# The first two attention steps' score maxima placed between the projections of the second batch, in a Trainium2 transformer layer

**Trace summary.** The page is one execution under the profiler, slowest core; times in us unless marked ns, Lnnn a source line. Parts: engine busy times, 40 slices in busy tenths (PEclk is TensorE's granted clock), DMA queues, the critical chain, the costliest instruction groups (busy, mean ns, idle before and its releaser), DMA issues.

```text
span 1156.0 us, 22835 instructions
## 1 busy us (share of the span) xinstructions
PE 1087.2 (94%) x8224; PEld 766.8 (66%) x8224; DVE 791.1 (68%) x1873; ACT 515.6 (45%) x919; POOL 110.8 (10%) x211
## 2 busy tenths in 40 slices
PE   7999869999999999999989899999999999999996
PEld 5788634555555555555445688887888788888885
DVE  5555578898888888888982655647564665646444
ACT  4122106777777777777765432332313231233220
POOL 1235410000000000000000100100010000000001
PEclk9999967999999999999989899999999999999999
DMA  6786644434443433334656210012001020000000
GB/s 240 233 254 219 190 143 120 108 78 81 80 86 79 84 77 76 75 76 80 170 154 196 61 67 1 1 56 77 14 1 55 1 91 1 1 1 37 0 0 36
DMA packets 60310, 98.20 MB, mean 85 GB/s; under 512 B 9536, under 2 KB 26432, under 8 KB 60224
## 3 DMA queue, kind: packets, MB, share of 16 engines
q1 hardware_dynamic: 60224, 97.02, 31.3%
HBM read 58.46 MB, written 38.01 MB: 83 GB/s over the span
## 4 chain that ended last, share of the span: by engine, by line
PE 84%; DVE 6%; ACT 4%; DMA 2%; SPq 2%; issue 1%; POOL 1%; ACTq 0%; POOLq 0%; DVEq 0%
PE psum L1120 51%; PE psum L1219 13%; PE psum L1187 10%; PE psum L1173 7%; ACT probs L732 3%; PE psum L1196 2%; DVE psum L905 1%; DMA qk_parts<-rot_lo 1%; SPq L398 1%; DVE row_max L901 1%; PE psum L1310 1%; DMA sum_recip<-recip 1%; DVE res L1014 0%; DMA x_raw<-xT 0%; DVE x_lo L833 0%
## 5 line engine op out<-in xcount | busy, mean ns | idle before, releaser
L732 ACT ACTIVATE probs<-psum 128x512 f32<-128x512 f32 x576 | 312.6, 595 | 135.3 <-PE psum L1196 88.7
L905 DVE CUSTOM_DVE_ANT_0 psum<-psum,later 128x512 f32<-128x512 f32 (+3 forms) x512 | 240.5, 517 | 54.4 <-PE psum L1173 50.6
L1187 PE MATMUL psum<-q_st,k_st 50*128 50x512 f32 (+3 forms) x768 | 157.8, 429 | 27.6 <-ACT probs L732 25.8
L1219 PE MATMUL psum<-probs,v_pair 128*32 128x256 f32 (+1 forms) x2816 | 174.0, 351 | 0.0
L1173 PE MATMUL psum<-k_st,q_st 48*128 48x512 f32 (+3 forms) x768 | 153.4, 427 | 11.2 <-DVE row_max L905 5.9
L901 DVE TENSOR_REDUCE row_max<-psum 128x2 f32<-128x1024 f32 x128 | 156.4, 1222 | 6.0 <-PE psum L1173 1.9
L997 DVE TENSOR_TENSOR hid<-psum,hid 128x512 f32<-128x512 f32 x56 | 38.7, 691 | 152.0 <-PE psum L1120 152.0
L1187 PEld LDWEIGHTS psum<-q_st,k_st 50*128 50x128 f32 x768 | 73.6, 188 | 84.8 <-ACT probs L732 74.7
L783 ACT ACTIVATE hid<-psum 128x512 f32<-128x512 f32 x56 | 33.5, 598 | 206.9 <-PE psum L1120 189.1
L1173 PEld LDWEIGHTS psum<-k_st,q_st 48*128 48x128 f32 x768 | 73.6, 192 | 74.7 <-DVE row_max L905 41.0
L1219 PEld LDWEIGHTS psum<-probs,v_pair 128*32 128x32 f32 x2816 | 79.7, 110 | 50.6 <-ACT probs L732 14.5
(11 more groups left out here) (109 smaller groups left out, 1568.0 us busy)
## 6 DMA issues: line engine op xcount, KB each, us to landing
qk_parts<-rot_hi SPq DMA_DIRECT2D x32, 512.0 KB, 5.2
q_st<-qk_parts SPq DMA_DIRECT2D x64, 192.0 KB, 4.4
k_st<-qk_parts SPq DMA_DIRECT2D x64, 192.0 KB, 4.8
qk_parts<-rot_lo SPq DMA_DIRECT2D x16, 512.0 KB, 5.7
attn_raw<-o_sb SPq DMA_DIRECT2D x64, 128.0 KB, 2.5
q_st<-m_turn SPq DMA_DIRECT2D x256, 2.0 KB
recip<-sum_recip SPq DMA_DIRECT2D x16, 256.0 KB
attn<-attn_raw SPq DMA_DIRECT2D x16, 256.0 KB
```

The costliest lines, as they stand in the source:

```text
L732: nc.scalar.activation(probs[:, n, :], st_ps[n % ST_RING], ACT.Exp, scale=SCALE)\
L905: ins = nc.vector.tensor_tensor_reduce(scores[:, h, 0:w], scores[:, h, 0:w], later[:, BLK - w:], 1.0, 2 * MASKED, ALU.add, ALU.max, own[:, ...
L1187: mm = nc.tensor.matmul(to[h], k_st[s][rows, kb * P:(kb + 1) * P], q_st[s][rows, q0 * P:(q0 + blocks) * P], start=True, stop=not cut)
L1219: mm = nc.tensor.matmul(o_ps[rows:rows + 2 * HD, cols:cols + count * P].rearrange("r (q x) -> r q x", x=P), v_pair[j % 2][:, kb, h, :], we ...
```

**Timings so far.**

| what | value |
|---|---|
| median of 3 runs | 1158.69 us |
| profiled execution, its time / its span | 1157.76 us / 1156.0 us |
| PE busy | 1087.2 us (94%) |
| DVE busy | 791.1 us (68%) |
| ACT busy | 515.6 us (45%) |
| POOL busy | 110.8 us (10%) |
| DMA | 98.20 MB, mean 85 GB/s |
| chain that ended last | PE 84%, DVE 6%, ACT 4%, DMA 2% |

**Reference program.**

```python
# x: (2, 1024, 512) f32; 32 heads of 16; wq, wk, wv, wo: (512, 512); gate_w, up_w: (1792, 512); down_w: (512, 1792)
def rotary_pos_emb(x):                       # x0, x1: even and odd elements of a head
    out = stack([x0 * cos - x1 * sin, x0 * sin + x1 * cos], axis=-1)
def attention_fwd(x, wq, wk, wv, wo, n_heads=32):
    xq, xk, xv = (x @ wq.T), (x @ wk.T), (x @ wv.T)          # each (B, T, heads, 16)
    xq, xk = rotary_pos_emb(xq), rotary_pos_emb(xk)
    scores = einsum('bqhd,bkhd->bhqk', xq, xk) * 16 ** -0.5
    scores = where(causal, scores, -1e30)
    return einsum('bhqk,bkhd->bqhd', softmax(scores), xv).reshape(B, T, C) @ wo.T
x = layernorm(x + attention_fwd(x, wq, wk, wv, wo))
nx = x * rsqrt(mean(x * x) + 1e-5) * ln_w
x = layernorm(x + (silu(nx @ gate_w.T) * (nx @ up_w.T)) @ down_w.T)
```

**Change tried.** All 24 events of maxima of steps 0 and 1 move into the projections of blocks 2 and 3 (the second batch). On TensorE each group of these blocks is now followed by its tile of v, and the places a and b (after each half of the group), c and d (after each half of the v tile) hold an event each, by the table `LEAD`. These events use one set of two banks (`lead_ps`), where steps before used two sets in turn. On VectorE the rotary work of a group is done one group later, its four products ahead of event a and its two sums behind it. The first two slots are loaded at the start of block 2 and the other two at the start of block 3, so the constants, masks and small tiles are made earlier and the small tiles get memory of their own. `rot_hi` and `rot_lo` lie past `probs`. ScalarE waits for the last `rot_lo` before its first exponential, and the attention loop starts at step 2.

```diff
 EVENTS = len(MAX_UNITS)
-MASKS_MADE = 5 + 1 + 8
+MASKS_MADE = 3 + 1 + 2 * 4
+
+
+LEAD_STEPS = 2
+LEAD = {NBLK - 2: ("", "bcd", "bcd", "abcd"), NBLK - 1: ("abcd", "abcd", "abcd", "ab")}
...
+        O_AT = fixed.at
         o_sb = [fixed(f"o_sb{r}", [P, BLK]) for r in range(2)]
...
+        row_max = [fixed(f"row_max{r}", [P, 2, 2, QB]) for r in range(2)]
+        neg_max = fixed("neg_max", [P, 2, QB])
...
         rot = [a(f"rot{r}", [P, 2, BLK]) for r in range(2)]
+        a.at = max(a.at, PROBS_AT + P_RING * BLK * 4)
         rot_hi = [a(f"rot_hi{r}", [P, 2, BLK], F32R) for r in range(2)]
...
+        d_lo.append(Place(nc, O_AT)("d_lo1", [P, DIM], F32R))
...
+        lead_ps = psum[:, 6:8, :]
         st_ps = bank[4:4 + ST_RING]
         o_ps = bank[7]
...
+            def load_x(tb):
+                sp.wait_ge(x_lo_done, KT * (tb - 1))
+                sp.dma_start(x_raw[tb % 2][:], xT_tiles[:, :, tb * BLK:(tb + 1) * BLK]).then_inc(x_in[tb % 2], 16)
             for tb in range(NBLK):
-                if 1 <= tb < NBLK - 1:
-
-                    sp.wait_ge(x_lo_done, KT * tb)
-                    sp.dma_start(x_raw[(tb + 1) % 2][:], xT_tiles[:, :, (tb + 1) * BLK:(tb + 2) * BLK])\
-                        .then_inc(x_in[(tb + 1) % 2], 16)
+                if tb == 1:
+                    load_x(2)
+                if tb == NBLK - 2:
+                    all_stored(SEQ // BLK)
+                    load(0, 0)
+                    load(1, 1)
+                if tb == NBLK - 1:
+                    load(2, 2)
+                    load(3, 3)
                 cols = slice(tb * BLK % SEQ, tb * BLK % SEQ + BLK)
                 for g in range(4):
+                    if tb == 1 and g == 2:
+                        load_x(3)
                     if tb == NBLK - 1 and g == 1:
-
-                        all_stored(SEQ // BLK)
-                        load(0, 0)
-                        load(1, 1)
+                        place_maxima(0, 0)
...
-                if not isinstance(t, int) or t >= 1:
+                if not isinstance(t, int) or t >= SLOTS - 1:
-                if not isinstance(t, int) or t >= 1:
+                if not isinstance(t, int) or t >= LEAD_STEPS:
...
+            sp.wait_ge(v_done, NBLK * ST)
+            for t in range(LEAD_STEPS, SLOTS):
+                step(t, t)
+                for k in range((t - LEAD_STEPS) * 2, (t - LEAD_STEPS) * 2 + 2):
+                    sp.dma_start(gate_sb[:, k, :], by_tile(gateT)[:, k, :]).then_inc(ffn_w_in, 16)
             all_stored(NBLK)
-            for t in range(SLOTS):
-                step(t, t)
...
+            pool.wait_ge(small_made, MASKS_MADE)
+            rotated_lo(0, 0)
+            pool.wait_ge(w_lo_done, 2 * KT + 1)
+            stack_constants(range(SLOTS - 1))
+            pool.wait_ge(stack_const, 2 * (SLOTS - 1))
+            rotated_lo(0, 1)
+            pool.wait_ge(x_lo_done, KT * (NBLK - 1))
+            stack_constants([SLOTS - 1])
+            pool.wait_ge(stack_const, 2 * SLOTS)
+            rotated_lo(1, 0)
+            negated(0, 0)
+            rotated_lo(1, 1)
+            pool.wait_ge(x_lo_done, KT * NBLK)
+            for r in range(2):
+                make(nc.gpsimd.memset(v_pair[r][:], 1.0))
+            pool.wait_ge(small_made, MASKS_MADE + 2)
+            pool.wait_ge(v_free, 2 + NBLK * ST)
...
+            def rotated_hi(tb, g):
+                act.wait_ge(rot_done, tb * 4 + g + 1)
+                act.wait_ge(qk_stored[g % 2], tb * 96 + g // 2 * 48 + 1)
+                nc.scalar.copy(rot_hi[g % 2][:], rot[g % 2][:]).then_inc(rot_hi_done, 1)
...
+                    if g == 0:
+            x_hi_of(NBLK - 1)
+            for tb in range(NBLK - 2, NBLK):
+                for g in range(4):
+                    v_out(tb, g)
+                    rotated_hi(tb, g)
+
+            act.wait_ge(rot_lo_done, 4 * NBLK)
...
+            def maxima(t, e):
+                if e == 1 and t >= 1:
+                    join(t - 1)
+                qb, c, w = MAX_UNITS[e]
+                src = lead_ps if t < LEAD_STEPS else max_ps[e % MAX_SETS]
+                own = row_max[t % 2]
+                dve.wait_ge(max_scores, t * EVENTS + e + 1)
...
+            x_lo_of(NBLK - 1, range(KT))
+            dve.wait_ge(small_made, MASKS_MADE)
+            behind = None
+            for tb in range(NBLK - 2, NBLK):
+                for g in range(4):
+                    places = LEAD[tb][g]
+                    if behind:
+                        rotary_terms(*behind)
+                    lead(places[:places.count("a")])
+                    if behind:
+                        rotary_sums(*behind)
+                    lead(places[places.count("a"):])
+                    behind = tb, g
+            rotary_terms(*behind)
+            rotary_sums(*behind)
...
+            dve.wait_ge(o_stored[0], 16 * STEPS)
...
+                if t < LEAD_STEPS:
+                    to = lead_ps
+                    at_least(pe, max_taken, t * EVENTS + e)
+                else:
+                    to = max_ps[e % MAX_SETS]
+                    if t == LEAD_STEPS and e < MAX_SETS:
+                        pe.wait_ge(proj_free, 2 + 4 * NBLK - MAX_SETS + e + 1)
+                    else:
+                        pe.wait_ge(max_taken, t * EVENTS + e + 1 - MAX_SETS)
...
+                        if t == LEAD_STEPS and own == 0:
+                            pe.wait_ge(v_free, 2 + NBLK * ST)
+                        if t == LEAD_STEPS and own == 1:
+                            pe.wait_ge(max_taken, LEAD_STEPS * EVENTS)
+                        st_scores_of(before, before, own)
...
             pe.wait_ge(small_made, MASKS_MADE)
-            step(0, 0, late=False, between=rest_of_v)
-            step(1, 1, late=False)
-            pe.wait_ge(v_free, 2 + NBLK * ST)
-            for t in range(2, STEPS):
-                step(t, t)
+            for tb in range(NBLK - 2, NBLK):
+                n, j = tb // 2, tb % 2
+                for g in range(4):
+                    places = LEAD[tb][g]
+                    for half in range(2):
+                        project_half(n, j, g, half)
+                        lead("ab"[half:half + 1] if "ab"[half] in places else "")
+                    for half in range(2):
+                        project_v(n, j, g, range(half * 2, half * 2 + 2))
+                        lead("cd"[half:half + 1] if "cd"[half] in places else "")
+
+            for t in range(LEAD_STEPS, STEPS):
+                step(t)
```

More of the change, by code:

```diff
@@ L74 @@
 assert sum(n for unit in ST_UNITS for _, _, n in unit) == QB * (QB + 1) // 2
+assert sum(len(places) for groups in LEAD.values() for places in groups) == LEAD_STEPS * EVENTS
 assert UNITS % ST_RING == 0 and EVENTS % MAX_SETS == 0
@@ L158, in layer_kernel @@
         mhalf, var_eps, rstd1, ms_eps, rms, var_eps2, rstd2 = (norm_sb[:, n, :] for n in range(7))
+        O_AT = fixed.at
         o_sb = [fixed(f"o_sb{r}", [P, BLK]) for r in range(2)]
         recip = [fixed(f"recip{r}", [P, BLK]) for r in range(2)]
+        row_max = [fixed(f"row_max{r}", [P, 2, 2, QB]) for r in range(2)]
+        neg_max = fixed("neg_max", [P, 2, QB])
+        m_parts = fixed("m_parts", [P, 32], F32R)
+        m_turn = [fixed(f"m_turn{r}", [P, 32]) for r in range(2)]
+        pick = fixed("pick", [P, 2, P], BF16)
+        later = fixed("later", [P, BLK], BF16)
+        hide_q = fixed("hide_q", [P, HALF_P + P], BF16)
         SUMS = HEADS * SEQ // P
@@ L565, in rotated_lo @@
                     pool.sem_inc(rot_free, 1)
[L567 to L570, removed]
             made = [0]
@@ L585, in _ @@
             make(nc.gpsimd.memset(hide_q[:], 0.0))
-            for r in range(2):
-                make(nc.gpsimd.memset(v_pair[r][:], 1.0))
-            pool.wait_ge(small_made, 5)
+            pool.wait_ge(small_made, 3)
             make(nc.gpsimd.affine_select(
@@ L633, in negated @@
                     .then_inc(m_done, 1)
+            pool.wait_ge(small_made, MASKS_MADE)
[15 more added lines that the diff above has]
+            pool.wait_ge(v_free, 2 + NBLK * ST)
             def step(t, j):
-                negated(t, j)
+                if not (isinstance(t, int) and t == 0):
+                    negated(t, j)
                 values_of(t, j)
@@ L845, in _, with rotary_terms @@
             dve.wait_ge(tables_in, 32)
-            for tb in range(NBLK):
+            def rotary_terms(tb, g):
                 cos_j, sin_j = (t[:, tb % 2 * BLK:(tb % 2 + 1) * BLK] for t in (cos_sb, sin_sb))
-                for g in range(4):
[L849 to L862, removed]
+                use = tb * 4 + g
+                even, odd = proj_ps[g % 2]
+                dve.wait_ge(proj_done, use + 1)
+                nc.vector.tensor_tensor(term[0][:], even, cos_j, ALU.mult)
+                nc.vector.tensor_tensor(term[1][:], odd, sin_j, ALU.mult)
+                nc.vector.tensor_tensor(term[2][:], even, sin_j, ALU.mult)
```

(163 more changed lines are left out.)

32 lines of the change are left out of this document (7 added, 25 removed).

**Outcome.** The edit saved 0.74% of the run time.

The changed kernel takes 1149.18 us (median of 4 runs, 1148.85 to 1151.05), beside 1157.91 us for the kernel before (median of 4, the earlier three among them). The ratio is 0.9926, with a 95% interval of 0.9908 to 0.9944: 8.7 us faster, where 18.7 were forecast and the range ended at 1149. The profiled execution after took 1151.05 us, its span 1149.3 us; before it was 1157.76 and 1156.0.

What follows compares the result with a forecast made beforehand. The prediction took TensorE to bound the projections and VectorE the two steps of maxima alone. Gains of 16.5 us from step 2's earlier start and 1.5 us from full clock led to 1140 us, range 1133 to 1149 in 8 of 10.

Steps and rivals of the forecast that it cites:

- where the time was: Projections bound by TensorE (20.00 of 20 us busy); the two steps of maxima alone by VectorE (18.55 of 20).
- VectorE has room: In blocks 2 and 3, VectorE needs 29 us for events and 33 for rotary work: 62 in 73 us.
- through at 156 us: End of the projections: 288 matmuls (64 us), score matmuls (some 9) and waits (4) let TensorE finish about then.
- The 4 us added for waits: Projections of blocks 2 and 3: with one set of banks, events wait a few tenths each, 4 us over 24.
- effectively 160: Start of attention's step 2: effectively at 160 us instead of 176.5.
- what that start was worth, 16.5 us: Step 2 starting effectively at 160 us instead of 176.5 was claimed to gain 16.5 us.
- near 161: First exponential, after the last group's products and sums (4.1 us), rot_hi (1.05) and rot_lo (2.40): near 161 us.
- 1.5 us more for a full clock: Start of the attention steps: TensorE enters them at full clock, gaining 1.5 us more.
- from step 3 on nothing changes: Rest of the kernel, from attention's step 3 on: no change claimed.
- The rival: Projections: q and k loads against stores hold up TensorE, 22 us of waits, 1163 us; slower by over 0.3%: 0.03.

**Why the prediction was right in its sign and too high in its size.**

**The cause of the gain.** The kernel became 8.7 us faster (ratio 0.9926), since the 97.9 us from block 2's first matmul to VectorE's first event of step 2 became 81.8 (78.38 to 160.15). In this stretch TensorE's idle time fell from 14.7 to 0.8 us; the other 2.2 us are matmuls that no longer run at half clock. Of the idle time 6.13 us were no matter of the events as such, but a stall that their move removes: before, TensorE stood still in the last block for a copy of v that stood on ScalarE behind a rot_hi that waited for a store. With that copy alone put ahead in the kernel before, it took 1153.36 us (ratio 0.9951 [0.9936, 0.9966]): 4.6 us between the medians (3.9 to 7.4 by the ratio's interval), about half of the gain or more, with all 24 events still in series. The remaining 4 us come with the rest of the change, whose parts (the events' places, the earlier loads) were not told apart. As the changed kernel stands, moving the second half of the events brought next to nothing: with step 1's 12 events put back in series it took 1149.74 us, 0.6 more, which the runs can't tell from none. They brought 5.6 us at step 2's start, and 3.6 of these were lost again at once, as told below.

**Right: where the time was, and that VectorE has room.** The prediction put VectorE's work at 62 us in a window of 73, and found that the projections could take it. They did, with 57.2 us of work in 81.8: TensorE was busy for 20.00 of 20 us from 100 to 140 us, with VectorE at 14.29 and 14.57. TensorE was to be through at 156 us; it was at 158.3, since the 288 and 48 matmuls that were counted are 76.3 us at 0.227 us from start to start, and not 73. The 4 us added for waits were about right. Step 2's first event came at 160.15 us, where "effectively 160" was said.

**Wrong: what that start was worth, 16.5 us.** The failing step is to have compared step 2's start with VectorE's first event before (176.65) while it is the exponentials that were held. By the prediction's own terms they couldn't start before 156 + 4.1 + 1.05 + 2.40 = 163.6 us, not "near 161". They started at 163.47, against 176.10 before: 12.6 us, and that is what all of attention kept (12.9). With the wait for the last rot_lo put ahead of the 13th exponential in place of the first, the exponentials started 2.5 us earlier, but the maxima's transposition only 1.7 (1146.63 us in all, ratio 0.9903): the other 1.9 us were VectorE's join of two small operands, which took 2.04 us while GpSimd computed rot_lo and 0.16 us elsewhere. With half of the events back in series rot_lo was over in time, the join took 0.16 us, and the 1.9 us were gone. The prediction had no term for that.

**Wrong: 1.5 us more for a full clock.** TensorE came to the steps at full clock, then stood still for 3.98 us, for the exponentials. The granted clock was 0.50 from 163.7 to 177.2 us, though TensorE was busy for 2.00 of each 2 us from 168 to 176. Before, it was 0.50 until 189.0, 12.4 us into step 2. From step 1's transposition of maxima to step 2's took 16.07 us before and 16.33 after, where the next ones took 13.7: the clock cost as much as before, and the term was worth nothing.

**Wrong: "from step 3 on nothing changes".** Two things did. The small tiles' own memory moved the feed-forward part's tiles by 2,624 bytes, and d_lo1 elsewhere: its matmuls went from 389 ns to 391 and 392 for some operands, and 536.7 us became 538.9. In the kernel before, those addresses alone cost 2.6 us between the medians (ratio 1.0024 [1.0011, 1.0037]), and 1.7 us in that part of the profiled execution. And in the profiled execution TensorE fell to half clock twice at the end of attention, not once, for 10 us the second time: 4.0 us of lead. With 17 idle-filling matmuls there the clock stayed at 1.00 and the projection's first sum came 2.8 us earlier; in the kernel before the same matmuls brought nothing (1159.32 against 1158.0 us), since the reciprocals of the sums came last there. With the wait for rot_lo put later, the trace had no second stretch either, and this turn took 19.6 us in place of 23.5. Over several runs this second loss is smaller, 1.1 us between the medians, and not told apart from none.

**The sum for the profiled executions:** 16.5 - 3.6 (wait for rot_lo and held join) - 4.0 (half clock at the end of attention) - 2.2 (addresses) = 6.7 us, the difference of the spans. Of these the third term was seen in one execution. The clock of the other three speaks for its absence there, but they were only 1.5 to 2.2 us faster: some 2 us of their loss have no account.

**The rival didn't come.** The way to a slower kernel was that the loads of q and k hold up the projections. The opposite happened: ScalarE waited 12.4 us for the stores before and nothing in the changed kernel's 75 to 165 us. The prediction took these 12.4 us for a danger only. The last 7.2 of them held up the copy of v that TensorE stood still for (6.13 us), so they were a part of the time to be won.

**The range** (1133 to 1149) missed by 0.2 us. It held nothing for losses behind the place of the change.

**What to carry to other kernels.**

Work that is moved under another stage is worth the difference at the next thing that is held, not at the engine that did the work: follow each of the stages behind it (here the exponentials) to what releases it, and add up those terms. Before the gain of a large move is credited to it, look for a stall in the same stretch that a one-line reordering removes; here such a reordering alone won 4.6 us, against 8.7 for the whole change. When tiles get memory of their own, compare the matmuls' mean durations in parts that the change doesn't touch.

**What the runs showed of the hardware that was not expected.**

- The pace of f32r matmuls depends on their operands' addresses: 389 ns against 391 and 392 on average for the same 128x512 matmuls, 8.16 against 8.21 us on average per feed-forward step. Which addresses are good, these runs don't show.
- A VectorE instruction with two small SBUF inputs (128x8) took 2.04 and 2.07 us in place of 0.16 while GpSimd ran an instruction of 2.34 us on 128x1024 elements.
- The granted clock fell to 0.50 while TensorE stood still for 3.98 us, and stayed there for 13.5 us, most of them with TensorE fully busy. A stall that long isn't needed: with the wait for rot_lo put later the longest gap was 1.43 us, and the clock still was 0.50 from 164.0 to 174.2 us.
- At the end of attention the clock fell a second time, at 597.1 us, in one of several idle gaps of 0.76 us. The Trainium skill, "TensorE: Matmul & The Clock Gate", section "A second HAM failure mode: psum-queue depth-cycling", tells of short idle gaps between groups of matmuls that make the clock go back and forth. The fall at 597 us agrees with it, and so does the trace with 17 matmuls put into the gaps, at 1.00 throughout. But the kernel before and the one with the late wait have the same gaps of 0.76 us behind their one stretch at half clock, and their clock didn't fall again; what decides it, these runs don't show.
